# A recurrent step on TensorE: the r gate's four low-part products stand behind three instead of four of n's low-weight products

### What is the reference?

```
x = x + L0_ffn(L0_cond(...))          # top-k mask, then a block-quantized FFN
x = x + L1_ffn(gru(cond, x))          # GRU over T = 256 steps, then a quantized FFN

def cell(h, x):                       # h: 4 x 256
    gi = x @ W_ih + b_ih;  gh = h @ W_hh + b_hh
    r = sigmoid(i_r + h_r);  z = sigmoid(i_z + h_z)
    n = tanh(i_n + r * h_n)
    return (1 - z) * n + z * h
```

### Which lines change?

`product` gets a list of the tiles that it does, numbered KC * c + k with KC = 2. n's low-weight group does tiles 0, 1 and 2 before the wait for the low part, and tile 3 behind r's last group. The products of a step and what they add into are the same.

```diff
-            def product(gate, w, part, hp, at, last=None):
+            def product(gate, w, part, hp, at, last=None, tiles=(0, 1, 2, 3)):
 
                 for c in range(KC):
-                    for k in range(KC):
+                    for k in (k for k in range(KC) if KC * c + k in tiles):
                         lhsT = w[:, k, gate * H + c * P:gate * H + (c + 1) * P]
...
                 product(0, wlo, 0, hp, at)
                 product(0, whi, 0, hp, at)
                 pe.wait_ge(ncopy_ok, t + 1)
-                product(2, wlo, 0, hp, at)
+                product(2, wlo, 0, hp, at, tiles=(0, 1, 2))
                 pe.wait_ge(hlo_ok, t + 1)
                 product(0, whi, 1, hp, at, r_ps)
+                product(2, wlo, 0, hp, at, tiles=(3,))
                 product(2, whi, "both", hp, at, n_ps)
```

### Where does the old version spend its time?

How to read it: one execution, slowest core, us unless ns; L and a number is a source line. 1 busy time by engine, 2 the same in 40 slices (tenths; PEclk the granted TensorE clock), 3 DMA queues, 4 the chain that set the end, 5 groups by cost and what they waited for, 6 DMA issues and landing times.

```text
span 631.5 us, 24051 instructions
## 1 busy us (share of the span) xinstructions
PE 472.3 (75%) x9613; PEld 362.7 (57%) x9613; DVE 457.5 (72%) x2295; ACT 318.4 (50%) x1589; POOL 99.9 (16%) x241
## 2 busy tenths in 40 slices
PE   2000566653788998999899899989989998978761
PEld 2000444431666865786687588668758866965631
DVE  5999999999488568657856865885686588457642
ACT  4159666636357345545454454554545445444532
POOL 3140000004103003200600320060032005001112
PEclk9999999999955555555555555555555555555555
DMA  8204200000000000000000000000000000000000
GB/s 313 121 1 133 68 2 1 2 2 0 1 4 2 3 4 2 4 9 6 4 3 12 3 4 11 4 3 4 11 4 3 12 3 4 3 12 2 4 9 8
DMA packets 8327, 12.55 MB, mean 20 GB/s; under 512 B 764, under 2 KB 6936, under 8 KB 8216
## 3 DMA queue, kind: packets, MB, share of 16 engines
q1 hardware_dynamic: 8072, 10.50, 4.9%
q10 hardware_dynamic: 144, 0.52, 0.3%
HBM read 9.98 MB, written 1.05 MB: 17 GB/s over the span
## 4 chain that ended last, share of the span: by engine, by line
PE 48%; DVE 30%; ACT 13%; issue 6%; POOL 2%; DMA 1%; SPq 0%; DVEq 0%; ACTq 0%; POOLq 0%
PE pk L890 30%; PE psA L804 6%; DVE hit L1040 5%; DVE hpart L1286 4%; DVE pk L1281 3%; ACT rrow L623 3%; PE psB L804 2%; ACT w_d L496 2%; ACT wq L496 2%; DVE sg L1054 2%; PE psB L847 2%; PE psB L783 2%; PE psA L761 2%; DVE low L1047 1%; ACT zrow L625 1%
## 5 line engine op out<-in xcount | busy, mean ns | idle before, releaser
L890 PE MATMUL pk<-hpart,whi 128*128 128x4 f16 (+1 forms) x5120 | 227.2, 168 | 0.0
L890 PEld LDWEIGHTS pk<-hpart,wlo 128*128 128x128 f16 x3072 | 147.9, 106 | 123.6 <-DVE hpart L1286 120.2
L890 PE MATMUL pk<-hpart,wlo 128*128 128x4 f16 x3072 | 188.0, 169 | 39.9 <-DVE hpart L1286 23.9
L890 PEld LDWEIGHTS pk<-hpart,whi 128*128 128x128 f16 x5120 | 195.9, 104 | 0.0
L1281 DVE TENSOR_TENSOR_SCAN pk<-rrow,pk 128x24 f32<-128x24 f32 x256 | 54.2, 212 | 98.3 <-ACT rrow L623 88.4
L623 ACT ACTIVATE rrow<-pk 128x8 f32<-128x8 f32 x256 | 46.2, 181 | 134.5 <-PE pk L890 129.2
L688 PE MATMUL psA<-onesb,hit 128*128 128x1 bf16 x512 | 33.8, 171 | 58.0 <-DVE hit L1040 54.6
L625 ACT ACTIVATE zrow<-pk 128x8 f32<-128x8 f32 x256 | 46.4, 181 | 59.7 <-PE pk L890 59.7
L1286 DVE TENSOR_TENSOR_SCAN hpart<-zrow,pk 128x24 f16<-128x24 f32 x256 | 51.9, 203 | 33.6 <-ACT pk L627 33.1
L688 PEld LDWEIGHTS psA<-onesb,hit 128*128 128x128 bf16 x512 | 23.5, 107 | 64.4 <-issue 51.3
L1291 DVE TENSOR_TENSOR hpart<-pk,hpart 128x8 f16<-128x8 f32 x256 | 44.3, 173 | 8.9
(11 more groups left out here) (225 smaller groups left out, 800.8 us busy)
## 6 DMA issues: line engine op xcount, KB each, us to landing
w_g<-in_L_ffn_w_gate_dram SPq DMA_DIRECT2D x2, 1024.0 KB, 5.7
w_u<-in_L_ffn_w_up_dram SPq DMA_DIRECT2D x2, 1024.0 KB, 6.9
w_d<-in_L_ffn_w_down_dram SPq DMA_DIRECT2D x2, 1024.0 KB, 7.7
xs<-in_x_dram SPq DMA_DIRECT2D x4, 256.0 KB, 5.6
out_dram<-res SPq DMA_DIRECT2D x32, 32.0 KB, 1.6
whh<-in_L_cond_W_hh_dram SPq DMA_DIRECT2D x1, 768.0 KB, 9.7
wih<-in_L_cond_W_ih_dram SPq DMA_DIRECT2D x1, 768.0 KB, 10.9
cond_bc<-in_cond_dram ACTq DMA_DIRECT2D x1, 512.0 KB, 4.9
```

What stands on the lines that cost most here:

```text
L890: mm = nc.tensor.matmul(o, lhsT, rhs, start=False, stop=(last is not None and k == KC - 1), skip_group_check=True)
```

### What were the times without the change?

| | |
|---|---|
| median of three runs | 633.55 us (633.14 to 633.62) |
| profiled execution | 633.32 us, span 631.5 us |
| PE busy | 472.3 us (75%) |
| VectorE busy | 457.5 us (72%) |
| ScalarE busy | 318.4 us (50%) |
| chain that ended last | PE 48%, VectorE 30%, ScalarE 13%, issue 6% |

### What happened to the run time?

The kernel needs nearly the same time, 0.46% more.

The changed kernel takes 636.68 us (median of five runs, 636.1 to 637.41) against 633.62 us for the kernel before (median of five too): 3.06 us more, a ratio of 1.0046 (1.0032 to 1.0061). The profiled execution took 636.1 us, its span is 634.3 us.

The account below looks back on a forecast made before the run. The prediction took TensorE's in-order wait for the low part, with z's side nearly without slack, as the bound. Losses of 0.7 + 1.1 = 1.8 us, of which 1.4 were kept, gave 634.9 us, range 633.0 to 636.8.

Parts of the forecast that it names:

- the low part comes just in time for the thirteenth product: Recurrence steps: low part reaches TensorE some 0.01 us before it is asked for; asking 26 ns earlier means waiting 10 to 20 ns.
- r's gain is lost: Recurrence steps: r's sum comes only 6 to 16 ns earlier, while z's products and tanh shift later with nearly no slack.
- 152 steps: Recurrence: 86 steps with r's sigmoid in the chain lose about 8 ns, 66 others about 16 ns; 1.8 us, 1.4 kept.
- 30 of the 152: Recurrence: another 30 or so steps that start a run of TensorE bound by its own work, counted among the 16 ns losers.
- nothing changes where TensorE is behind with its own work: Recurrence steps where TensorE is late: the low part is long there, so the change costs nothing.
- The strongest way to the other side: Low part arrives 26 ns before the thirteenth product, no wait; 86 steps gain up to 26 ns, 631.5 us; faster by over 0.2%: 0.12.

### Why was the prediction right on the direction and too small in the loss?

The main cause of the 3.06 us (633.62 to 636.68): the change asks for the state's low part after eleven products instead of twelve, and the low part is not there yet. TensorE, which takes its products in program order, stands still for about 20 ns, and z's sum, behind it in the queue, comes 20 ns later (the run of 32 products to it takes 1.05 us instead of 1.03). z's sum sets z's sigmoid, tanh and the new state, so most steps grow from 1.59 to 1.61 us. With one of z's products put in the place of the moved one, the kernel took 633.63 us against 633.48; with a second product moved, 640.75 us. The loss goes with the number of products ahead of the wait, and not with the split.

- *That the low part comes just in time for the thirteenth product, and too late for the twelfth.* Right. Read from where VectorE's subtraction ends and from the 0.05 to 0.06 us from the end of a VectorE instruction to TensorE's start, the arrival was put at 0.30 to 0.31 us after the step's first weight load. It is 0.31 us with three products of n ahead and 0.31 with two.
- *That r's gain is lost because z's side has no slack.* Right. r's sum came 10 ns earlier (0.60 to 0.59 us), and the steps on r's side went from 1.59 to 1.61 us all the same. It held more widely than the prediction used it. In each of the 146 steps that took 1.585 to 1.600 us before, those that the chain gives to r's side among them, the scan for the new state starts 0.03 us after tanh's end, and r * h_n + i_n had ended 75 ns (the median) before tanh began. When tanh does wait for it, as with the low part written early and the old order, it begins 34 ns after. So r's side had some 40 ns to spare. A run bears this out: with the changed order, the low part written early and a second wait on ScalarE, r's sigmoid came 39 ns later than in the kernel before, and these steps took the same 1.594 us. r's advance could buy nothing there, and z's delay was paid in full (1.613 us).
- *That 152 steps lose, 86 of them about 8 ns and 66 about 16 ns, 1.8 us in all, of which 1.4 us were kept: 634.9 us.* The size failed here: the measured time is 1.8 us above the forecast and only 0.1 us below the upper end of the range, 636.8 us. The number of steps came out near: 160 grew by 12 ns or more. That is partly luck, since 30 of the 152 were put in without a row. The loss per step was too small on both kinds. The wait was put at 10 to 20 ns, and it is about 20. The steps on r's side were put at 8 ns, on the chain's word that r's side sets them; z's side sets them, and 92 such steps lost 1.38 us (69 of them 12 ns or more) where 0.7 was put. All the others together lost 1.58 us where 1.1 was put. The cut from 1.8 to 1.4 us had no row behind it.
- *That nothing changes where TensorE is behind with its own work.* Right: 32 products take 0.83 us in the kernels before and after and with two products moved.
- *The strongest way to the other side, that the low part comes a good 26 ns before it is asked for.* It did not happen: in the kernel before the low part was asked for only about 0.01 us after it came. The figure for that case is a little off too (86 steps of 26 ns are 2.2 us, which gives 631.3 to 631.4 us and not 631.5), and with tanh on z's side setting these steps, r's 26 ns would have bought nothing in them.

The Trainium skill, "TensorE: Matmul & The Clock Gate", Part 3, The mechanism, says that matmuls start and end strictly in program order. The trace agrees: in the 20 ns of the wait none of the products behind it that needed only the high part was begun. The same section says that a weight load can be pulled ahead of matmuls in flight when it goes to a row group that does not conflict, or to the background weight buffer. Here the weights behind the wait, which had been in SBUF since before the recurrence, were not loaded ahead of it: their first load stands 0.31 us after the step's first, when the low part came.

### What carries over to other kernels?

A wait in an in-order queue costs everything behind it, so before work is taken from ahead of a wait, the arrival of what it waits for is read from the producer's end plus the hop between the two engines, and set against the products ahead of it; a wait that shows no idle time may still have only 0.01 us to spare. Which of two sides sets a step is read from what the joining instruction starts behind, and not from the chain's shares alone: the chain gave 92 steps to r's side, but in 82 of them, as in all 45 of z's, the new state's scan started 0.03 to 0.04 us after tanh's end. Advancing the side that has time to spare gains nothing, and delaying the other costs in full. Work moved behind a wait is best replaced by ready work from the side that sets the step; here that brought the time back to 633.63 us and no lower.

### What did the runs show that was not expected?

- In the two kernels that write the low part early, ScalarE got a second wait ahead of r's sigmoid, for something from the step before; it was taken for free. With it the wait for r's sum stood as an entry of its own, and the sigmoid started 0.09 us after the last product instead of 0.02. Over a loop of 256 steps this is of the size of the effects that were to be measured.
- The profile never names the low part as what TensorE waited for, though it costs about 20 ns in some 160 steps: the wait appears only as a stretched run of products. It is found by the length of the run, product by product, and not in the list of waits.
